# Fewer parameter loads, and tables and taps made ahead of the weight transposes

### What is the reference?

```python
x = x + _L0_conv_ref(_ln_c(x), ...)
...
# in _L0_conv_ref
qkv = x @ w_qkv.T + b_qkv                       # 12 heads of 32 channels
q = layer_norm(dwconv3x3(q, w_pool_q), g_q, b_q)   # the same 3x3 taps for every head
k = layer_norm(dwconv3x3(k, w_pool_k), g_k, b_k)
v = layer_norm(dwconv3x3(v, w_pool_v), g_v, b_v)
Rh = rel_pos_h[rel_idx]
Rw = rel_pos_w[rel_idx]
rel_h = jnp.einsum('bhwc,hkc->bhwk', r_q, Rh)
rel_w = jnp.einsum('bhwc,wkc->bhwk', r_q, Rw)
attn = softmax(q @ k * scale + rel_h + rel_w)
o = (attn @ v + q) @ w_proj.T + b_proj
...
t = t + _L0_ffn_ref(_ln_t(t), ...)
```

### What was edited?

The loads that filled the four head copies one by one become one load each, with a source that repeats: 8 loads of rel_raw become 2, 12 of taps_raw become 3, 16 of gain and shift become 4. The taps and tables are now loaded ahead of the weights, and b1 has a semaphore of its own. TensorE makes the two table jobs ahead of the weight transposes; ScalarE, not VectorE, copies them out, ahead of the weights; GpSimd, not VectorE, clears the table.

```diff
-JOBS = [("w", ty, 0, 0) for ty in range(3)]
-JOBS += [("xT", k, h, 0) for h in range(2) for k in range(KD)] + [("table", i, 0, 0) for i in range(2)] + [("b1", 0, 0, 0)]
+JOBS = [("table", i, 0, 0) for i in range(2)] + [("w", ty, 0, 0) for ty in range(3)]
+JOBS += [("xT", k, h, 0) for h in range(2) for k in range(KD)] + [("b1", 0, 0, 0)]
...
+            def every_head(a):
+                return a.unsqueeze(1).to_broadcast([a.shape[0], GH, HD])
...
+            for ty in range(3):
+                sp.dma_start(taps_raw[:, ty, :, :], every_head(pools[ty])).then_inc(rel_loaded, 16)
+            for i, n in enumerate("hw"):
+                sp.dma_start(rel_raw[:, i, :, :], every_head(A[f"L0_conv_rel_pos_{n}"][0:REL, :])).then_inc(rel_loaded, 16)
             sp.dma_start(w_raw[:, :, :], w_qkv[0]).then_inc(w_loaded, 16)
-            for i, n in enumerate("hw"):
-                for r in range(GH):
-                    sp.dma_start(rel_raw[:, i, r, :], A[f"L0_conv_rel_pos_{n}"][0:REL, :]).then_inc(rel_loaded, 16)
-            for ty in range(3):
-                for r in range(GH):
-                    sp.dma_start(taps_raw[:, ty, r, :], pools[ty]).then_inc(rel_loaded, 16)
-            sp.dma_start(b1_raw[:, :], ...).then_inc(rel_loaded, 16)
+            sp.dma_start(b1_raw[:, :], ...).then_inc(b1_loaded, 16)
...
-                for r in range(GH):
-                    sp.dma_start(gain[:, i, r, :], row(A[f"L0_conv_g_{n}"]).partition_broadcast(P)).then_inc(params_loaded, 16)
-                    sp.dma_start(shift[:, i, r, :], row(A[f"L0_conv_b_{n}"]).partition_broadcast(P)).then_inc(params_loaded, 16)
+                for to, name in ((gain, "g"), (shift, "b")):
+                    everywhere = bass.AP(A[f"L0_conv_{name}_{n}"].tensor, 0, [[0, P], [0, GH], [1, HD]])
+                    sp.dma_start(to[:, i, :, :], everywhere).then_inc(params_loaded, 16)
...
+            pool.memset(table[:, :, :, :], 0.0).then_inc(table_zero, 1)
             pool.wait_ge(consts, 2)
             pool.wait_ge(var_ready, 1)
...
-            pe.wait_ge(consts, 1)
-            turn_weights(0)
-            ...  (the x transposes)
             pe.wait_ge(rel_loaded, N_REL)
             pe.wait_ge(consts, 3)
             for i in range(2):
                 bank, full = begin(("table", i, 0, 0))
...
+            turn_weights(0)
+            ...  (the x transposes)
+            pe.wait_ge(b1_loaded, 16)
             bank, full = begin(("b1", 0, 0, 0))
...
+            act.wait_ge(table_zero, 1)
+            for i in range(2):
+                bank, done = begin(("table", i, 0, 0))
+                if i == 0:
+                    nc.scalar.activation(taps[:, :, :].rearrange("p y t -> p (y t)"), bank[:, P:P + 3 * TAPS], ACT.Copy)
+                for r in range(GH):
+                    last = nc.scalar.activation(table[r * HD:(r + 1) * HD, i, :, r], bank[r * HD:(r + 1) * HD, 0:REL], ACT.Copy)
+                last.then_inc(done, 1)
             turned_weights(0)
...
-            step(dve.memset(table[:, :, :, :], 0.0))
-            for i in range(2):
-                ...  (the same copies on VectorE)
```

More of the change, by code:

```diff
@@ L302, in metaformer_block @@
         params_loaded, rel_loaded = sem("params_loaded"), sem("rel_loaded")
-        bias_loaded = sem("bias_loaded")
+        bias_loaded, b1_loaded = sem("bias_loaded"), sem("b1_loaded")
+        table_zero = sem("table_zero")
         w_loaded = sem("w_loaded")
@@ L439, in _ @@
                 sp.dma_start(x_first[:, t, :], x_dram[:, t, :]).then_inc(x_loaded[i], 16)
+            for ty in range(3):
+                sp.dma_start(taps_raw[:, ty, :, :], every_head(pools[ty])).then_inc(rel_loaded, 16)
+            for i, n in enumerate("hw"):
+                sp.dma_start(rel_raw[:, i, :, :], every_head(A[f"L0_conv_rel_pos_{n}"][0:REL, :])).then_inc(rel_loaded, 16)
             sp.dma_start(w_raw[:, :, :], w_qkv[0]).then_inc(w_loaded, 16)
-            for i, n in enumerate("hw"):
-                for r in range(GH):
-                    sp.dma_start(rel_raw[:, i, r, :], A[f"L0_conv_rel_pos_{n}"][0:REL, :]).then_inc(rel_loaded, 16)
-            for ty in range(3):
-                for r in range(GH):
-                    sp.dma_start(taps_raw[:, ty, r, :], pools[ty]).then_inc(rel_loaded, 16)
-            sp.dma_start(b1_raw[:, :], A["L0_ffn_b1"].rearrange("e (f p) -> (e f) p", p=P)).then_inc(rel_loaded, 16)
+            sp.dma_start(b1_raw[:, :], A["L0_ffn_b1"].rearrange("e (f p) -> (e f) p", p=P)).then_inc(b1_loaded, 16)
             for g in range(NG):
@@ L595, in _ @@
             sp.wait_ge(out_stored, 16 * NT)
-        N_REL = 16 * (2 * GH + 3 * GH + 1)
-        N_PARAMS = 16 * (4 * GH + 2 * GH + 3)
+        N_REL = 16 * (2 + 3)
+        N_PARAMS = 16 * (4 + 2 * GH + 3)
         @block.gpsimd
@@ L799, in _ @@
                 mm.then_inc(full, 1)
+            turn_weights(0)
+            for h, k in [(h, k) for h in range(2) for k in range(KD)]:
+                bank, full = begin(("xT", k, h, 0))
+                for t in range(HT):
+                    if k == 0:
+                        pe.wait_ge(x_normed, h * HT + t + 1)
+                    mm = nc.tensor.transpose(bank[:, t * P:(t + 1) * P], normed[:, h * HT + t, k * P:(k + 1) * P], ident[:, :])
+                mm.then_inc(full, 1)
+            pe.wait_ge(b1_loaded, 16)
             bank, full = begin(("b1", 0, 0, 0))
```

### Where does the old version spend its time?

One profiled execution on the slowest core, in us unless ns is written; L12 is line 12 of the kernel. 1 busy time (PEld: TensorE's weight loads), 2 busy tenths in 40 slices (PEclk: granted clock), 3 DMA queues, 4 the chain that ended last, 5 costly groups with the idle time before them and its releaser, 6 DMA issues. The chain is left out here.

```text
span 840.7 us, 11310 instructions
## 1 busy us (share of the span) xinstructions
PE 717.5 (85%) x4144; PEld 395.1 (47%) x4144; DVE 542.3 (65%) x778; ACT 357.6 (43%) x638; POOL 97.8 (12%) x106
## 2 busy tenths in 40 slices
PE   4681579895989985989989898999979999999995
PEld 3261122440332351322223445645868787887872
DVE  5587989949868769897244266445244646556484
ACT  3246022564435465334675324032234636455460
POOL 2323120110020101050101000210000000000004
PEclk9876597997999998899999799999989999999998
DMA  4106422045006037305900000290298999999945
GB/s 115 18 20 149 101 49 38 1 127 107 22 1 101 0 101 115 115 1 101 348 28 1 1 9 1 69 360 3 72 367 295 385 338 373 345 364 363 353 167 159
DMA packets 111784, 119.42 MB, mean 142 GB/s; under 512 B 59572, under 2 KB 104128, under 8 KB 111744
## 3 DMA queue, kind: packets, MB, share of 16 engines
q1 hardware_dynamic: 109728, 112.80, 42.9%
q0 software_dynamic: 2016, 6.10, 2.1%
HBM read 92.43 MB, written 13.86 MB: 126 GB/s over the span
## 5 line engine op out<-in xcount | busy, mean ns | idle before, releaser
L1289 ACT ACTIVATE prob_T<-S 128x512 f32<-128x512 f32 x192 | 104.6, 597 | 126.9 <-PE S L881 126.4
L1521 DVE SCALAR_TENSOR_TENSOR w_lo<-stage,w_hi 128x1536 f16<-128x1536 f32 x48 | 84.2, 1754 | 93.6 <-ACT w_hi L1261 93.6
L1497 DVE TENSOR_REDUCE row_max<-AUX 128x1 f32<-128x512 f32 x192 | 121.2, 683 | 24.1 <-PE AUX L863 23.6
L881 PE MATMUL S<-stack_q,stack_k 128*128 128x512 f16 x384 | 105.8, 399 | 12.5 <-ACT prob_T L1289 12.5
L863 PE MATMUL AUX<-stack_k,stack_q 128*128 128x512 f16 x192 | 74.1, 441 | 48.5 <-issue 26.0
L1261 ACT ACTIVATE w_hi<-stage 128x1536 f16<-128x1536 f32 x48 | 71.6, 1491 | 101.6 <-DMA stage<-in_L_ffn_W 97.7
L1412 DVE SCALAR_TENSOR_TENSOR conv<-image,taps,conv 128x1024 f32<-128x1024 f32 x72 | 98.5, 1370 | 10.4 <-ACT conv L1177 8.2
L881 PEld LDWEIGHTS S<-stack_q,stack_k 128*128 128x128 f16 x384 | 34.2, 101 | 92.5 <-ACT prob_T L1289 38.2
L1068 PE MATMUL S<-sx_T,w 128*128 128x128 f32 x576 | 69.0, 283 | 6.7 <-ACT sx_T L1334 6.6
L863 PEld LDWEIGHTS AUX<-stack_k,stack_q 128*128 128x128 f16 x192 | 17.7, 100 | 117.4 <-issue 56.8
L1068 PEld LDWEIGHTS S<-sx_T,w 128*128 128x128 f32 x576 | 67.6, 198 | 9.3 <-ACT sx_T L1334 9.3
(11 more groups left out here) (234 smaller groups left out, 998.6 us busy)
## 6 DMA issues: line engine op xcount, KB each, us to landing
w<-in_L_ffn_W SPq DMA_DIRECT2D x48, 768.0 KB, 6.8
stage<-in_L_ffn_W SPq DMA_DIRECT2D x48, 768.0 KB, 10.8
rel_rows<-rel_or_w SPq DMA_DIRECT2D x12, 392.0 KB, 2.5
rel_or_w<-rel_rows SPq DMA_DIRECT2D x24, 128.0 KB, 3.2
b_s<-in_L_ffn_b SPq DMA_DIRECT2D x16, 192.0 KB, 9.2
slot_in<-bp_row SPq DMA_DIRECT2D x15, 192.0 KB, 7.8
normed_or_o<-slot_in SPq DMA_DIRECT2D x15, 192.0 KB, 10.1
slot_out<-normed_or_o POOLq DMA_DIRECT2D x14, 192.0 KB, 5.8
```

The lines of the kernel that those rows point to most:

```text
L881: mm = nc.tensor.matmul(S[:, u % SB, :], k[:, r, t * P:(t + 1) * P], q[:, r, h * HALF:(h + 1) * HALF], start=(k is not stack_k2), stop=(k ...
L1289: nc.scalar.activation(prob_T[:, N % PROBS, j, :], S[:, u % SB, :], ACT.Exp).then_inc(probs_ready, 1)
L1497: nc.vector.tensor_reduce(row_max[:, r, t, h:h + 1], AUX[b][:, :], AX.X, ALU.max).then_inc(aux_done[b], 1)
L1521: nc.vector.scalar_tensor_tensor(to, src, W_SCALE, high, ALU.mult, ALU.subtract).then_inc(signal, 1)
```

### What were the times without the change?

| | before |
|---|---|
| median of 3 runs | 841.08 us (838.12 to 841.64) |
| profiled execution, time | 842.34 us |
| its span | 840.7 us |
| TensorE matmul busy | 717.5 us, 85% |
| VectorE busy | 542.3 us, 65% |
| ScalarE busy | 357.6 us, 43% |
| GpSimd busy | 97.8 us, 12% |
| mean granted TensorE clock | 0.926 |

### What was expected?

In the first 30 us it saw no throughput limit, only one serial chain from load to convolution. 841.1 us less 1.9 (earlier projection) and 0.9 (clock) gave 838.3 us, range 835.6 to 841.5.

### What happened to the run time?

New time over old: 0.9959, so close to no change.

The kernel after took 836.97 us (median of 16 runs) against 840.41 us before (16 runs): ratio 0.9959, 95% interval 0.9944 to 0.9975. So it is faster by 0.3 to 0.4%, which is 2.4 to 3.4 us by these ratios. Busy times hardly moved (TensorE 717.5 us as before, VectorE 539.6, ScalarE 359.9 us).

A forecast was written before the change was run, and what follows sets the result against it.

The forecast's parts named there:

- first term: Start, up to first projection: table detour removed brings it 2.4 us forward, less likeliest 0.5 us lost; net 1.9 us.
- the second: First projection half: its low clock (0.50) may vanish, saving 2 us, or move to the transposes; 0.9 us put down.
- The detour: Between x transposes and first projection: table matmuls and VectorE copies, projection at 22.67 us; without them near 20.3 us.
- the crowding: Weight transposes and ScalarE's table copies crowd the x transposes' 13.85 us start: 0 to 1.5 us lost, likeliest 0.5.
- The way to slower that the forecast named: Small packets ahead of weights and nine ScalarE table copies hold x transposes some 6 us, at low clock: about 845 us.
- Fewer loads were to bring nothing by themselves: Parameter loads at the start: fewer issues gain nothing by themselves, since nobody on the chain waits for them.
- the estimate for the weights: Weight load at the start: now behind five other issues, four old ones took 1.51 us; 2 us of delay estimated.
- The gain was to be carried to the end: From the start to the kernel's end: the chain is serial up to the first scores, so the gain is kept.

### Why the prediction came out right, and which of its steps failed

The forecast was 838.3 us, 2.8 us less than before; measured were 836.97 us in one comparison and 838.14 us in another, 0.41 and 0.28% less than before. The total held. Its first term did not, and the second was read from one execution. So the agreement is partly luck: the first term brought 0.3 us and not 1.9, and part of the measured gain has no place in the traces.

**The main cause.** The change takes a stretch of thin table matmuls, and a wait for their copies, out from between the x transposes and the first projection, and the merged loads keep this from delaying the weights. That both parts are needed is shown by leaving one out: merged loads alone gave a ratio of 0.9991 (0.9977 to 1.0005), the new order with the loads left single 1.0014 (0.9995 to 1.0033), both together 0.9959 (0.9944 to 0.9975) and, in the second comparison, 0.9972 (0.9955 to 0.9990). The last interval overlaps with that of the merged loads alone, so the part of the order is the less sharply shown. That such a stretch costs is shown by putting it back into the new kernel: 1.0029 (1.0013 to 1.0046), and 1.0049 (1.0025 to 1.0074) with a longer one, the whole gain lost and more. By which way it costs is shown only in part: in the traces the shorter stretch put the projection 1.1 to 1.8 us later, and the kernel lost 4.8 to 5.9 us.

**The order was to bring the projection forward by 2.4 us, less 0 to 1.5 us, likeliest 0.5, by which the weights and ScalarE's table copies crowd the x transposes.** The detour itself went as forecast: from the end of the x transposes to the projection it was 2.8 and 2.7 us in the two traces of before, and 0.2 and 0.4 us in the two of after. The step that failed is the crowding. Counted from the end of the statistics of x, the x transposes started 2.95 us later in both traces of before, and 6.05 and 6.17 us later in the two of after: 3.1 to 3.2 us lost, twice the upper end that was allowed. The transposes themselves took about 1 us less (6.02 and 4.92 us, then 5.06 and 3.94), so on average the projection came 0.3 us sooner (11.17 to 10.91 us).

The weights were issued 1.9 us later (4.95 against 3.02 us), as was estimated, but TensorE did not wait for them: their transposes followed on the table matmuls at 13.31 us without a gap. ScalarE held the x transposes: its table load of 1.28 us, done at 1.04 us before and not counted in the forecast, now ran behind the table matmuls at 12.85 us, then came 2.29 us of table copies, and only then the weight copy that frees the bank for x. With a tiny copy that pulls the load to the start, the x transposes came 1.2 to 1.3 us sooner. The Trainium skill (ScalarE: Activation LUTs, "Table-load gate — why the first call is slow") says that the load is placed right before the ACTIVATE that needs it. The traces agree in the order of the program, as the load carries the line of ScalarE's first copy in both kernels; in time it ran right before that copy in after alone, and in before it had ended at 2.3 us, with the first copy at 12.02 us. The same page's 1283 ns for it ("What ACT_TABLE_LOAD costs") agrees with the 1.28 us here. The way to slower that the forecast named, ScalarE's copies holding the x transposes back by some 6 us, thus came by about half.

**The low clock of the first projection was given a little under half of 2 us, 0.9 us.** The direction held, and the size about did, but the basis was thin. One trace of before showed that half of the projection in 4.63 us at a granted clock of 0.50, a second trace of the same kernel 2.94 us at 1.00. So the low clock differs between executions of one kernel, and how often it comes went with the order of work: over 93 executions of before the mean granted clock was 0.928, over 26 of after 0.932, over 20 of after with the stretch put back 0.926. Every tested kernel with the stretch lay at 0.925 to 0.929 and every kernel without it at 0.931 to 0.933. Within the executions of before 0.001 of mean clock went with 0.21 us, within those of after with 0.39 us; for the difference of 0.0035 that gives 0.7 to 1.4 us, an estimate that takes the clock for the cause of these differences. The clock alone does not decide: the new order with single loads had a mean of 0.9316 and no gain. The Trainium skill (TensorE: Matmul & The Clock Gate, "What's actually happening") says that one kernel shows different numbers of slow matmuls at its start from one run to the next; the two traces of before agree for the x transposes, which took 6.02 us in one and 4.92 us in the other.

**Fewer loads were to bring nothing by themselves.** That held alone (0.9991, with 1 inside the interval). But the estimate for the weights counted five issues ahead of them, which only the merge makes possible, and the forecast gave the merge no worth for that. With single loads ahead of the weights, these were issued at 10.30 us and not at 4.95, and the x transposes started 2.0 to 2.1 us later.

**The gain was to be carried to the end.** Between the first traces of before and after it was: 1.85 us at the first image, 1.81 us at the first row maximum, 1.71 us at the first store. The second traces do not show it so: there the first image came 0.9 us later in after (24.09 against 23.21 us; counted from the end of the statistics the two are alike), the first row maximum 0.2 us sooner (89.52 against 89.75 us) and the first store 1.6 us sooner (823.89 against 825.50 us). From the first row maximum to the first store the two traces of before differ by 1.5 us (734.21 and 735.75 us).

**What stays open.** 0.3 us of position and an estimated 0.7 to 1.4 us of clock make 1.0 to 1.7 us of the 2.4 to 3.4 us measured. The clock is also seen behind the projection: from the first convolution to the first row maximum six of the eleven traces took 61.8 to 62.2 us at a granted clock of 0.68 or 0.69, and five 60.7 to 61.1 us at 0.73. Of the five traces with the old order four were of the slower sort, of the four with the new order one, and of the two with the stretch put back one. That makes some 0.5 us of the difference between the orders, an estimate from few traces, and not in addition to that from the mean clock. Where the rest of the gain arises, no trace shows. The three parts of the new order (table matmuls first, their copies on ScalarE, the clearing on GpSimd) were not tested apart. Nor is there a trace of one of the longer executions (844.5 us and above) of the kernels with the stretch put back, so the stage in which they lose their clock is not known. And when the early table load brought the projection another 1.5 to 2.3 us forward in its trace, the time did not follow (0.9965, 0.9949 to 0.9981).

### What carries over to other kernels?

When work is moved ahead of the critical path, walk every engine's queue in the new order, not only that of the engine that was freed: the copies went to an idle ScalarE, whose table load and copies then stood in front of the weight copies and held the x transposes back by 3.1 to 3.2 us, where the detour had cost 2.4. A merge of small loads that is worth little alone (0.9991 here, with 1 inside the interval) can be what makes a reordering affordable. A slow stretch in one trace may belong to that execution: where differences are below half a per cent, take a second trace of each kernel and the mean clock of many executions before a term is put on it.

### What did the runs show of the hardware that was not expected?

The first transposes of a trace ran at a slower pace than later ones although the profile shows a granted clock of 1.00 for both. The view by line, then the windows, of before, 18 to 20 us (columns of the first: busy us, mean ns of one, idle before):

```profile
L786 PE MATMUL AUX<-ident,normed_or_o 128*128 128x128 f32 x9 | 2.1, 421 | 0.0
```

```profile
18.00:20.00 2.00, 2.00 (x10) 1.67 (x9) 0.00 (x0) 1.30 (x3) 0.00 (x0) 1.00 0.10 16
```

The same two views of the kernel with the new order and single loads, 20 to 22 us:

```profile
L802 PE MATMUL AUX<-ident,normed_or_o 128*128 128x128 f32 x17 | 2.1, 280 | 0.0
```

```profile
20.00:22.00 2.00, 2.00 (x18) 1.70 (x16) 0.00 (x0) 1.88 (x4) 0.00 (x0) 1.00 0.14 22
```

The same transposes take 421 ns or 280 ns at a shown 1.00. The two are not the same 1.00: the trace of before has its first clock entry only at 20.05 us, so the value shown for 18 to 20 us stands for no entry, while the other trace has entries from 19.84 us on. In all eleven traces the first entry (at 16.3 to 21.9 us) marks the change: the x transposes that had ended by then took 417 to 421 ns each by the median, and those that began behind it about 273 ns (in the first trace of before all 24 had ended by then). So their total differs with where the entry falls: in the first trace of after two of the 24 came behind it and they took 5.06 us, in the second 13 did and they took 3.94 us. Ahead of the first entry the durations tell the pace, and the clock shown does not.
